# Ten more products with zeros on TensorE, eight of them ahead of the transposition of the normed x

**Profile.** The page is one execution under the profiler, slowest core; times in us unless marked ns, Lnnn a source line. Parts: engine busy times, 40 slices in busy tenths (PEclk is TensorE's granted clock), DMA queues, the critical chain, the costliest instruction groups (busy, mean ns, idle before and its releaser), DMA issues.

```text
span 61.0 us, 1153 instructions; the slowest of 8 cores (57.6 to 61.0 us)
## 1 busy us (share of the span) xinstructions
PE 52.1 (85%) x324; PEld 45.7 (75%) x324; DVE 38.6 (63%) x125; ACT 31.6 (52%) x99; POOL 37.7 (62%) x65
## 2 busy tenths in 40 slices
PE   2989999999399999139999999999999999999400
PEld 2978799653242679039999998999999999999300
DVE  0346998959998999999452184638031546095950
ACT  4501141634523988919282598939764557674200
POOL 5895509999999921940006158895867867975000
PEclk9999999999999999995555699999999999999999
DMA  0888989700000000000000000000000000000022
GB/s 0 181 227 201 262 282 293 263 15 0 0 0 0 0 5 11 0 0 5 0 0 0 0 0 0 0 5 11 0 0 0 0 0 0 0 0 11 0 86 86
DMA packets 1158, 2.97 MB, mean 49 GB/s; under 512 B 128, under 2 KB 384, under 8 KB 1152
## 3 DMA queue, kind: packets, MB, share of 16 engines
q1 hardware_dynamic: 1152, 2.89, 16.9%
HBM read 2.63 MB, written 0.26 MB: 47 GB/s over the span
## 4 chain that ended last, share of the span: by engine, by line
PE 58%; DVE 23%; DMA 6%; issue 6%; DVEq 1%; SPq 1%; ACT 0%
PE state L601 7%; DMA second<-in_second 6%; DVE qs L874 5%; PE state L533 4%; PE state L534 4%; PE state L535 4%; PE state L590 3%; PE bank_v L601 3%; DVE ret_sb L888 3%; PE state L466 3%; PE bank_q L533 2%; PE bank_m L601 2%; PE bank_q L535 2%; PE bank_q L534 2%; PE bank_v L456 2%
## 5 line engine op out<-in xcount | busy, mean ns | idle before, releaser
L742 ACT ACTIVATE cbc<-state 128x256 f32<-128x256 f32 x16 | 6.1, 383 | 5.6 <-PE state L590 5.6
L767 POOL TENSOR_TENSOR kv<-qk,v 128x512 f32<-128x512 f32 x7 | 7.3, 1065 | 2.2 <-ACT v L639 2.2
L466 PE MATMUL state<-kv,upto_now 128*128 128x512 f32 x16 | 7.7, 593 | 0.0
L1147 POOL TENSOR_TENSOR hid<-part,cbc 128x256 f32<-128x256 f32 x8 | 5.8, 732 | 1.8 <-DVE part L983 0.9
L1147 POOL TENSOR_TENSOR part<-sil,cbc 128x256 f32<-128x256 f32 x8 | 5.8, 733 | 1.6 <-ACT cbc L742 1.0
L533 PE MATMUL state<-xm_hi,w_up 128*128 128x256 f32 x18 | 6.3, 347 | 0.0
L983 DVE TENSOR_TENSOR hid<-state,part 128x256 f32<-128x256 f32 x8 | 3.2, 421 | 4.7 <-PE state L535 3.0
L601 PE MATMUL state<-w_down,hid 128*128 128x128 f32 x36 | 5.8, 278 | 0.0
L534 PE MATMUL state<-xm_hi,w_up 128*128 128x256 f32 x18 | 5.4, 302 | 0.0
L590 PE MATMUL state<-comb_t,sel 128*128 128x256 f32 x16 | 5.4, 337 | 0.0
L535 PE MATMUL state<-xm_lo,w_up 128*128 128x256 f32 x18 | 5.3, 297 | 0.0
(11 more groups left out here) (191 smaller groups left out, 162.2 us busy)
## 6 DMA issues: line engine op xcount, KB each, us to landing
g_in<-in_gates SPq DMA_DIRECT2D x1, 584.0 KB, 8.0
u_in<-in_ups SPq DMA_DIRECT2D x1, 576.0 KB, 9.0
w_down<-in_downs SPq DMA_DIRECT2D x1, 576.0 KB, 9.9
third<-in_third SPq DMA_DIRECT2D x1, 320.0 KB, 5.6
second<-in_second SPq DMA_DIRECT2D x1, 257.0 KB, 3.9
first<-in_first SPq DMA_DIRECT2D x1, 256.0 KB, 2.8
result<-x SPq DMA_DIRECT2D x2, 128.0 KB, 1.7
```

The costliest lines, as they stand in the source:

```text
L466: mm(state[r][:, half(h)], upto_now[:, :], kv[b][r][h][:, :], start=True, stop=True).then_inc(sems["pre_ps"], 1)
L767: return engine.tensor_tensor(kv[b][r][h][:, :].rearrange("p (h v u) -> p h v u", v=DH, u=DH), k.unsqueeze(2).broadcast_to([P, HH, DH, DH] ...
L1147: tt(dst[:, :], other[:, :], cbc[n - 1][:, :], ALU.mult).then_inc(weight_used(b, n)[0], 1)
```

**Starting point.**

| what | value |
|---|---|
| time, median of 3 runs | 63.0 us (62.52 to 63.15) |
| time of the profiled execution | 62.88 us |
| its span, the slowest of 8 cores (core 2) | 61.0 us |
| spans of cores 0 to 7 | 59.5, 60.3, 61.0, 60.3, 57.7, 57.6, 60.4, 60.7 us |
| mean granted clock of cores 0 to 7 | 0.971, 0.943, 0.944, 0.943, 0.988, 0.990, 0.944, 0.944 |
| PE busy, core 2 | 52.1 us (85%) |
| DVE busy, core 2 | 38.6 us (63%) |
| ACT busy, core 2 | 31.6 us (52%) |
| POOL busy, core 2 | 37.7 us (62%) |
| products with zeros ahead of the experts, L415 into bank_q | 26 passes, 3.8 us |

**Reference program.**

```python
# x: 16 sequences x 256 tokens x 128 channels
h = layernorm(x)
Q, K, V = (einsum("bsd,hud->bshu", h, W) for W in (WQ, WK, WV))    # 16 heads of 8
Q, K = xpos_rotate(Q), xpos_rotate(K)
QK = einsum("bihd,bjhd->bhij", Q, K) * decay_mask                   # causal, no softmax
R = group_norm(einsum("bhij,bjhd->bihd", QK, V), gamma, beta)
x = x + layernorm(R @ WO)
# mixture of experts, 16 experts of 64, the best 2 of each token, and a shared one of 128
h = layernorm(x)
combine = softmax of the top 2 of (h @ router_w.T + bias), scattered to 16 experts
hidden = silu(gate_all(h)) * up_all(h)
out = sum over experts of combine * down_all(hidden) + shared_expert(h)
x = x + layernorm(out)
```

**Change tried.** Only the list of TensorE's stages changes. One `warm.0` is added ahead of `centre_wk`, one between `centre_wv` and `project.0.0`, and eight `warm.1` to the eight ahead of `turn_xm.0.0`. The stages behind are the same, in the same order.

```diff
-        warm.0 warm.0 warm.0 warm.0 warm.0 warm.0 centre_wk centre_wv project.0.0 centre_wq project_v.0 project.0.1
-        project_v.1 project.1.0 sum_kv prefix.0.0.0 prefix.0.0.1 project.1.1 prefix.0.1.0 centre_wo prefix.0.1.1
-        turn_q prefix.1.0.0 prefix.1.0.1 prefix.1.1.0 turn_ret.0.0 inter project_out.0.0 prefix.1.1.1 turn_ret.0.1
-        warm.1 warm.1 project_out.0.1 warm.1 warm.1 warm.1 warm.1 warm.1 warm.1 warm.1 warm.1 turn_xm.0.0 turn_xm.0.1
-        warm.1 warm.1 warm.1 route.0 turn_ret.1.0 gate.0.0 turn_ret.1.1 up.0.0 up.0.1 gate.0.1 gate.0.2
+        warm.0 warm.0 warm.0 warm.0 warm.0 warm.0 warm.0 centre_wk centre_wv warm.0 project.0.0 centre_wq project_v.0
+        project.0.1 project_v.1 project.1.0 sum_kv prefix.0.0.0 prefix.0.0.1 project.1.1 prefix.0.1.0 centre_wo
+        prefix.0.1.1 turn_q prefix.1.0.0 prefix.1.0.1 prefix.1.1.0 turn_ret.0.0 inter project_out.0.0 prefix.1.1.1
+        turn_ret.0.1 warm.1 warm.1 project_out.0.1 warm.1 warm.1 warm.1 warm.1 warm.1 warm.1 warm.1 warm.1 warm.1
+        warm.1 warm.1 warm.1 warm.1 warm.1 warm.1 warm.1 turn_xm.0.0 turn_xm.0.1 warm.1 warm.1 warm.1 route.0
+        turn_ret.1.0 gate.0.0 turn_ret.1.1 up.0.0 up.0.1 gate.0.1 gate.0.2
...
```

More of the change, by code:

```diff
@@ new lines @@
+        project.0.1 project_v.1 project.1.0 sum_kv prefix.0.0.0 prefix.0.0.1 project.1.1 prefix.0.1.0 centre_wo
+        prefix.0.1.1 turn_q prefix.1.0.0 prefix.1.0.1 prefix.1.1.0 turn_ret.0.0 inter project_out.0.0 prefix.1.1.1
+        turn_ret.0.1 warm.1 warm.1 project_out.0.1 warm.1 warm.1 warm.1 warm.1 warm.1 warm.1 warm.1 warm.1 warm.1
+        warm.1 warm.1 warm.1 warm.1 warm.1 warm.1 warm.1 turn_xm.0.0 turn_xm.0.1 warm.1 warm.1 warm.1 route.0
+        turn_ret.1.0 gate.0.0 turn_ret.1.1 up.0.0 up.0.1 gate.0.1 gate.0.2 project_out.1.0 project_out.1.1 up.0.2
@@ new lines @@
+        gate.0.3 up.0.3 turn_comb.0 gate.0.4 gate.0.5 up.0.4 down.0.0.0 spread.0.0 up.0.5 gate.0.6 turn_xm.1.0
+        spread.0.1 down.0.0.1 turn_xm.1.1 gate.0.7 spread.0.2 gate.0.8 up.0.6 spread.0.3 route.1 down.0.1.1 spread.0.4
+        down.0.1.0 up.0.7 down.0.2.0 spread.0.5 down.0.2.1 down.0.3.0 gate.1.0 down.0.3.1 spread.0.6 gate.1.1
+        down.0.4.1 down.0.4.0 down.0.5.0 spread.0.7 turn_comb.1 up.0.8 up.1.0 spread.1.0 gate.1.2 gate.1.3 down.0.5.1
+        down.0.6.0 up.1.1 spread.1.1 down.0.6.1 down.0.7.1 down.0.7.0 down.0.8.0 spread.1.2 up.1.2 down.1.0.0
@@ L92 @@
+        down.0.8.1 spread.1.3 gate.1.4 gate.1.5 up.1.3 spread.1.4 gate.1.6 down.1.0.1 down.1.1.0 spread.1.5 up.1.4
+        gate.1.7 gate.1.8 spread.1.6 down.1.2.0 down.1.3.0 down.1.1.1 up.1.5 up.1.6 spread.1.7 down.1.4.0 down.1.2.1
+        up.1.7 down.1.5.0 up.1.8 down.1.6.0 down.1.3.1 down.1.4.1 down.1.5.1 down.1.7.0 down.1.8.0 down.1.6.1
+        down.1.7.1 down.1.8.1
     """,
```

**Outcome.**

| | before | after |
|---|---|---|
| time, median | 62.83 us (62.52 to 63.15, 4 runs) | 60.08 us (59.77 to 60.27, 4 runs) |
| profiled execution | 62.88 us | 59.77 us |
| its span, slowest core | 61.0 us (core 2) | 57.8 us (core 1) |
| PE busy, slowest core | 52.1 us | 50.5 us |
| passes recorded on PE, slowest core | 324 | 344 |

What follows compares the result with a forecast made beforehand. VectorE was taken to bound the kernel up to the transposition, TensorE from there to the end. Core 2's 61.0 us less 2.6 us gave a 58.4 us span; 1.9 us beyond the span made 60.3 us, range 59.4 to 61.4 us.

Steps and rivals of the forecast that it cites:

- The clock behind the wait: After the 2.30 us idle ahead of the transposition: core 2's granted clock, 0.50 from 30 to 32 us, should no longer fall.
- The size: From the transposition to the end: core 2 should need 31.5 us, as core 5 does, instead of 34.1 us, saving 2.6 us.
- The fill costs nothing: In the wait ahead of the transposition: eight products take about 1.95 us, leave some 0.35 us idle, add nothing to the path.
- The start: Two early products near the first projections: up to 0.5 us lost or 0.8 us won on core 2, left at zero.
- the sum: Span of the slowest core: 61.0 us less the 2.6 us gained behind the transposition, 58.4 us.
- The other side: One core's clock still falls in remaining idle or another wait: 63.0 us, or 63.5 with start delayed; within 1% given 0.06.
- VectorE sets the pace up to the transposition: Before the normed x is transposed: TensorE stands idle for 2.30 us until VectorE delivers `xm`.

**Why the prediction was right.**

The main cause is that TensorE no longer idles for 2.30 us ahead of the transposition of the normed x, and so is no longer throttled to half its clock through the first part of the experts' products. With the eight products in the wait alone the kernel took 60.43 us; with the two at the start alone, 62.73 us; before, 62.86 us on the same chip; with all ten, 60.08 us.

- **The clock behind the wait.** The step was that an idle stretch of 2.30 us makes the granted clock fall to 0.50, though not on every core, and that filling it prevents the fall. The records of seven executions of the kernel before have the fall on 49 of 56 cores, those of twelve with the eight products in the wait on 1 of 96. After the change the granted clock of core 2 is 1.00 from 28 to 32 us, where it was 0.50, and 20 matmul records instead of 11 go through from 30 to 32 us. With the wait left idle and the two early products added, it fell on all eight cores of the profiled execution. The Trainium skill ("TensorE: Matmul & The Clock Gate", section "What's actually happening") says that TensorE is throttled by default and that activity releases it. The traces agree: zeros multiplied by zeros, whose result is not read, held the clock at 1.00.
- **The size.** The prediction took what an undisturbed core needs from the transposition to the end, 31.5 us, against 34.1 us on core 2, a gain of 2.6 us. After the change core 2 needs 57.7 - 26.19 = 31.5 us. That term was right to 0.1 us. It was measured on a whole core and did not rest on the claim that TensorE is the bound all the way from there, which is not quite so: on core 1 after the change, the slowest, the chain of waits still runs through VectorE from 26.38 to 27.57 us. Comparing two cores of one execution gave it, since one of them had the same wait and kept its clock; the clock lost on core 2, (1 - 0.944) x 61.0 = 3.4 us, would have been too much.
- **The fill costs nothing.** The prediction had sixteen more passes take about 1.95 us and leave 0.35 us idle. They took 1.79 us and left 0.53 us. It was a small mis-sizing: 1.95 us includes the length of the last pass, and each further one costs only 0.112 us.
- **The start.** The prediction put the two early products at zero, between 0.5 us lost and 0.8 us won. After the change core 2 reached the transposition at 26.19 us instead of 26.86 us, and the slowest spans of the four executions were 57.8 to 58.3 us against the 58.4 us that the sum gave. The measured time is 0.2 us under the predicted 60.3 us. That this is owed to the two products is not shown: without both of them the kernel took 60.43 us (60.03 to 60.74), without the second alone 60.03 us (59.92 to 60.44), and these ranges overlap; without the eight, the two brought nothing measurable.
- **The other side.** The strongest way to no gain was said to be one core of eight still falling, which was to leave the time at 63.0 us. A fall, counted as a mean clock of 0.975 or less, came on 1 core of 96 with some 0.53 us idle. With only four products in the wait and 1.4 us idle it came on 12 of 40, and the time was 61.12 us: the danger was real, and it was rare once the fill was nearly complete. Its price was right only for a long fall. With four products in the wait one execution had a core at a mean of 0.928, which needed 60.7 - 26.46 = 34.2 us from the transposition to the end, and took 62.51 us. In the two executions in which exactly one core fell, with a mean of 0.970 and 0.971, the time was only 60.95 and 60.74 us. Core 0 of the kernel before shows such a shorter fall: a mean of 0.971, and 59.5 - 26.57 = 32.9 us from the transposition to the end, 1.4 us more than an undisturbed core and not 2.6 us.

The prediction also said that VectorE sets the pace up to the transposition. That left out the start, and the chain of waits shows how a slow start reaches the transposition. Before, on core 2, it runs through TensorE here (start us, us, what):

```profile
7.24 1.19 PE bank_v L456 x4
8.43 0.85 PE bank_q L445 x4
9.29 0.85 PE bank_k L456 x4
10.14 0.71 PE bank_k L445 x4
```

After, on core 1, the slowest then, it runs through VectorE in that stretch:

```profile
6.93 0.42 DVE rot_b L828
7.35 0.34 DVE bank_k L830
...
8.22 0.40 DVE x_st L779 x2
```

On core 2 TensorE stays on the chain until 13.03 us. With fast passes TensorE's projections drop off it, and what is left at the start is VectorE's own work.

**What to carry to other kernels.**

Where one engine feeds a tensor-bound stage and TensorE waits for it, price the wait by what comes after it too: read the granted clock, or the duration of equal products, in the stretch behind the wait, and compare with a core that did not fall. Products with zeros can fill such a wait for nothing as long as they end before the awaited data is there; fill nearly all of it, since on several cores the slowest one counts, and with four of the eight products in the wait at least one core was throttled in each of five executions. Judge such a change by the clocks of all cores over several executions, as which core falls differs each time.

**What the runs showed that was not expected.**

- At the start the granted clock reads 1.00 while the passes run at half rate. Here is core 2: the window from 0 to 4 us before the change, the products with zeros in it, and the same row after the change:

```profile
0.00:4.00 4.00, 2.83 (x12) 2.64 (x12) 1.23 (x1) 1.49 (x2) 3.17 (x10) 1.00 0.55 138
...
1.17 2.93 PE L415 MATMUL state<-zeros 128*128 128x128 f32 x12 [1.17 <-POOL zeros L1021]
...
1.17 3.36 PE L416 MATMUL state<-zeros 128*128 128x128 f32 x14 [1.17 <-POOL zeros L1022]
```

  A seventh product adds two passes and 3.36 - 2.93 = 0.43 us, 0.215 us a pass, against 0.112 us a pass ahead of the transposition. The same ratio separates the router's small products at a granted clock of 0.50 (1.2 GHz), before, from the same ones at 1.00 (2.4 GHz), after, which start 0.21 us and 0.11 us apart:

```profile
28.87 0.36 PE L542 MATMUL bank_v<-w_gate,xm_hi 128*128 128x16 f32 x1
29.08 0.36 PE L543 MATMUL bank_v<-w_gate,xm_hi 128*128 128x16 f32 x1
...
27.89 0.26 PE L543 MATMUL bank_v<-w_gate,xm_hi 128*128 128x16 f32 x1
28.00 0.26 PE L544 MATMUL bank_v<-w_gate,xm_hi 128*128 128x16 f32 x1
```

  So the durations must be read beside the granted clock, at the start above all.
- The moment at which passes become fast varies from core to core in one execution of one program. Four equal passes took 1.20 us from 5.48 us on core 2 of the kernel before and 0.68 us from 5.79 us on core 5; on core 2 four passes still took 0.92 us at 9.93 us. The Trainium skill ("TensorE: Matmul & The Clock Gate", section "What's actually happening") says that the window in which activity is watched is free-running and does not start anew with the kernel, and that the point at which the clock changes varies for that reason. The two cores with 1.40 and 1.42 us idle, of which one fell, agree with that, though no trace here shows the phase itself.
- All eight cores ran their experts' products from 36 to 52 us at a granted clock of 1.00, before and after the change.
